# The opening of a windowed cross-attention: keys projected apart from values, one-hot rows made on ACT, dummy products on PE

## The chip, the cores and the metric

One core of a Trainium2 chip runs the whole program. The metric is the device time of one execution in microseconds (us), and lower is better. The engines are PE (TensorE, matrix products), DVE (VectorE), ACT (ScalarE), POOL (GpSimd) and SP (SyncE, which here only issues transfers). Each engine works through its own list of instructions in order; the lists are tied together by semaphores.

## The reference, cut to what matters

There are 8 batches of 512 tokens with 256 features, and as many context rows. Each token carries an index, and it attends, with 16 heads of 16 features, only to the context rows whose position differs from its index by at most one.

```python
q = split(rmsnorm(x_tokens, gamma_q) @ Wq.T)
kn = rmsnorm(ctx, gamma_kv)
k = split(kn @ Wk.T)
v = split(kn @ Wv.T)
mask = (jnp.abs(ctx_pos - ctx_index_per_token[:, :, None]) <= 1)[:, None]
scores = jnp.einsum('bhqd,bhkd->bhqk', q, k) / math.sqrt(hd)
w = jnp.square(jax.nn.relu(scores))
w = jnp.where(mask, w, 0.0)
denom = jnp.maximum(w.sum(-1, keepdims=True), EPS_DEN)
out = jnp.einsum('bhqk,bhkd->bhqd', w / denom, v)
return x_tokens + out @ Wo.T
```

## The kernel before

The program first looks at all indices. Where they all lie in 0 to 63, as in these inputs, each engine takes the branch `near()`, and only that branch matters here.

**Tables and gathers.** For a batch the kernel keeps a table in SBUF: for each of the three neighbours (`WIN` = 3) and each of 64 index values a row with 256 key features and 256 value features. Every fp32 operand is split into a high part and a low part, both in fp32r, so a projection is three products (`PARTS`). Of the table, partitions 0 to 63 hold the high parts and 64 to 127 the low parts. A tile is 128 tokens; `keys(g, s)` and `values(g, s)` gather its three key rows and three value rows by three matrix products each with a one-hot matrix (`onehot_near`), into `k_ps` and `v_ps`. The one-hot matrix of a batch is made from an outer product on PE (`spread(b)`) and a Relu on ACT (`make_onehot(b)`).

**Pairs.** The 32 tiles are handled in 16 pairs `g`. On PE a pair is: keys, values, (from pair 2 on the transposes of pair g-2), keys, values, in odd pairs the spread of the next batch, `query(g+1)`, in some pairs `kv_project(u)` for the context of batch u, and `project_out(g-2)`. DVE multiplies the gathered keys with the query (`product(g, s)`), adds up (`reduce(g)`), and turns the scores of the pair before into weights (`sums`, `bound`, `invert`, `normalize`). ACT copies the values out of PSUM (`values_copy(g, s)`), the query (`query_copy`), squares tokens, and makes the high parts. POOL weighs the values. `query(g)` waits for `pair_w`, the weights of pair g-2, because their scratch lies in the query's bank.

**The opening.** SP loads the indices, the context columns of batches 0 and 1, the gammas, `wkv`, the first token columns, `wq` and the index rows, in this order. PE runs four dummy products (`WARM` = 4, 128 columns in fp32), then the sums of squares of the context by 128 columns of ones. Then come the table's products of batch 0, 512 columns wide, keys and values together, into three banks (`first_products(j, which)`); the inverse root mean squares of the context rows are moved to the table's partitions with three small products (`shift`), and ACT and DVE write the high and low parts (`first_table_high`, `first_table_low`). DVE also makes the spread's rows (`spread_rows`). Only when the whole table stands does the gather of pair 0 begin. The six other batches' root mean squares (`ctx_norms(1, ...)`) are worked out on DVE during pair 0.

Of the kernel before, what the change touches and what calls it, by code (L numbers as in the profile page):

```python
# [10 lines left out]
F32 = mybir.dt.float32  # L11
F32R = mybir.dt.float32r
# [7 lines left out]
P = 128  # L20
# [4 lines left out]
WIN = 3  # L25
# [11 lines left out]
WARM = 4  # L37
# [39 lines left out]
def window_attention(nc, x_rows, x_cols, ctx_rows, ctx_cols, idx_cols, idx_all, gammas, wq, wkv, wo, out):  # L77
    with ExitStack() as stack:
# [30 lines left out]
        odd_i32 = sb("odd_i32", [P, 1], I32)  # L109
        odd_of = sb("odd_of", [P, 1])  # L110
# [4 lines left out]
        col_i32 = sb("col_i32", [P, P], I32)  # L115
        spread_st = sb("spread_st", [P, P], F32R)
        spread_mv = sb("spread_mv", [P, 2, S], F32R)
# [56 lines left out]
        spread_i32 = wv[:, 0, 0:2 * S].rearrange("p (h t) -> p h t", h=2).bitcast(I32)  # L174
# [16 lines left out]
        first_banks = (a_ps, o_ps, kv_ps)  # L191
# [49 lines left out]
        spread_step = sem("spread_step")  # L241
        spread_ready = sem("spread_ready")
# [9 lines left out]
        first_ready = sem("first_ready")  # L252
        first_high = sem("first_high")
# [90 lines left out]
        def _(sp):  # L344
# [115 lines left out]
        def _(pool):  # L460
            nc.gpsimd.memset(ones[:, :], 1.0).then_inc(ones_ready, 1)
            nc.gpsimd.iota(row_i32[:, :], pattern=[[0, 1]], base=0, channel_multiplier=1).then_inc(row_step, 1)
            nc.gpsimd.iota(col_i32[:, :].rearrange("p (u r) -> p u r", u=2), pattern=[[0, 2], [1, BLK]], base=0,
                           channel_multiplier=0).then_inc(col_ready, 1)
# [17 lines left out]
            def near():  # L482
# [92 lines left out]
        def _(act):  # L575
            act.wait_ge(ones_ready, 1)

            nc.scalar.activation(c_root[0:1, 0:1], ones[0:1, 0:1], ACT.Sqrt)

# [14 lines left out]
            def near():  # L594
# [25 lines left out]
                def first_table_high(j):  # L620
                    act.wait_ge(*((kv_ready, 1) if j == WIN - 1 else (first_ready, j + 1)))
# [71 lines left out]
                for j in range(WIN):  # L693
                    first_columns_high(j)
# [796 lines left out]
```

## Time and profile before

| | |
|---|---|
| time, median of 3 runs | 142.9 us (142.55 to 145.7) |
| the profiled execution's own time | 142.51 us |
| its span, first to last instruction | 139.4 us |
| PE busy | 123.0 us (88% of the span) |
| DVE busy | 103.6 us (74%) |
| ACT busy | 95.2 us (68%) |
| POOL busy | 87.5 us (63%) |
| mean granted clock of TensorE | 0.951 |

The span covers the kernel's instructions; 3.1 us of the execution's time lie outside it. Busy times are sums over the whole span and hide that the first 41 us run differently from the rest. A granted clock of 1.00 is 2.4 GHz, 0.50 is 1.2 GHz.

### The profile page before, as it was taken

The page shows a single profiled execution, that of the slowest core. Times are in us where ns is not written, and L with a number is a line of the kernel's source. Part 1 is how long each engine was busy: PE and PEld are TensorE (multiplying, and loading weights), DVE is VectorE, ACT ScalarE, POOL GpSimd, SP SyncE. Part 2 cuts the span into 40 slices and gives each one's busy share as a digit, 9 for nine tenths or more (in the row PEclk, how much of TensorE's full clock was granted, in tenths as well). Part 3 has the DMA queues.
Part 4 walks back from the last instruction along what each step waited for, and adds up shares of the span by engine and source line. Part 5 has one row for each costly group of instructions (what it writes and reads, how often), then busy time and mean ns, then how long its engine had stood idle before and what let it go on. Part 6 is the DMA issues. An engine that isn't in the chain of part 4 may idle for free.

```text
span 139.4 us, 2705 instructions
## 1 busy us (share of the span) xinstructions
PE 123.0 (88%) x884; PEld 111.4 (80%) x884; DVE 103.6 (74%) x186; ACT 95.2 (68%) x228; POOL 87.5 (63%) x61
## 2 busy tenths in 40 slices
PE   0949969839989999999999999999999999992980
PEld 0938649628778899889998989898989989991980
DVE  4563544997097979797979797979797896989660
ACT  4540485663595988798789878896989697782410
POOL 4126009238056597778968895989597987659720
PEclk9995599995599999999999999999999999999999
DMA  3892102386069571886278556826787020220224
GB/s 54 311 323 98 66 0 79 135 239 156 2 153 296 119 189 40 260 200 177 80 254 196 157 161 208 207 103 184 226 213 289 7 75 1 75 75 5 75 108 134
DMA packets 11085, 19.98 MB, mean 143 GB/s; under 512 B 1704, under 2 KB 2984, under 8 KB 11064
## 3 DMA queue, kind: packets, MB, share of 16 engines
q1 hardware_dynamic: 10920, 19.60, 48.1%
q8 instruction: 9, 0.15, 0.5%
q10 hardware_dynamic: 144, 0.13, 0.3%
q14 instruction: 12, 0.10, 0.2%
HBM read 10.03 MB, written 4.19 MB: 102 GB/s over the span
## 4 chain that ended last, share of the span: by engine, by line
PE 80%; DVE 8%; issue 3%; POOL 2%; ACT 2%; DMA 1%; DVEq 0%; POOLq 0%; ACTq 0%
PE q_ps L1227 17%; PE o_ps L1227 15%; PE a_ps L1306 11%; PE k_ps L1279 8%; PE kv_ps L1227 7%; PE v_ps L1279 7%; PE kv_ps L1257 2%; POOL wv L501 2%; PE kv_ps L1244 2%; PE a_ps L1244 2%; PE o_ps L1244 2%; DVE prod L966 1%; PE k_ps L1221 1%; PE k_ps L1236 1%; DMA idx_sb<-idx_all 1%
## 5 line engine op out<-in xcount | busy, mean ns | idle before, releaser
L501 POOL TENSOR_TENSOR wv<-v_sb,w_sb 128x1536 f32<-128x1536 f32 x15 | 42.3, 2819 | 6.3 <-DVE w_sb L956 4.9
L491 POOL TENSOR_TENSOR xT_hl<-xT,xT_hl 128x512 fp32r<-128x512 f32 x16 | 20.7, 1291 | 34.5 <-ACT xT_hl L631 34.5
L966 DVE TENSOR_TENSOR prod<-k_ps,q_sb 128x768 f32<-128x768 f32 x32 | 30.6, 956 | 10.2 <-PE k_ps L1279 9.2
L1227 PE MATMUL q_ps<-wq_hl,xT_hl 128*128 128x256 f32 x192 | 27.9, 296 | 0.2 <-DVE w_sb L956 0.2
L1227 PEld LDWEIGHTS q_ps<-wq_hl,xT_hl 128*128 128x128 f32 x192 | 24.9, 197 | 3.0 <-issue 2.5
L662 ACT ACTIVATE v_sb<-v_ps 128x768 f32<-128x768 f32 x31 | 25.1, 810 | 2.8 <-PE v_ps L1279 2.3
L974 DVE TENSOR_REDUCE score<-prod 128x96 f32<-128x1536 f32 x15 | 26.1, 1743 | 0.0
L1227 PE MATMUL o_ps<-wo_hl,aT_hl 128*128 128x256 f32 x180 | 24.0, 282 | 0.0
L1227 PEld LDWEIGHTS o_ps<-wo_hl,aT_hl 128*128 128x128 f32 x180 | 22.6, 188 | 0.7
L1279 PE MATMUL k_ps<-table,onehot 128*128 128x256 f32 x96 | 18.4, 300 | 4.4 <-DVE prod L966 3.0
L1306 PE MATMUL a_ps<-ident,wv 128*128 128x128 f32 x168 | 20.6, 272 | 0.0
L1306 PEld LDWEIGHTS a_ps<-ident,wv 128*128 128x128 f32 x168 | 18.6, 141 | 0.0
L1279 PEld LDWEIGHTS k_ps<-table,onehot 128*128 128x128 f32 x96 | 14.1, 194 | 5.4 <-DVE prod L966 3.5
L520 POOL TENSOR_TENSOR x_sb<-o_sb,x_sb 128x512 f32<-128x512 f32 x14 | 18.0, 1289 | 0.5 <-ACT o_sb L691 0.5
L645 ACT ACTIVATE q_sb<-q_ps 128x512 f32<-128x512 f32 x16 | 9.6, 599 | 11.5 <-PE q_ps L1227 11.5
L1279 PE MATMUL v_ps<-table,onehot 128*128 128x256 f32 x96 | 16.8, 283 | 0.0
L1279 PEld LDWEIGHTS v_ps<-table,onehot 128*128 128x128 f32 x96 | 13.8, 191 | 0.1
L671 ACT ACTIVATE x_sq<-x_sb 128x256 f32<-128x256 f32 x32 | 13.2, 413 | 0.0
L1227 PE MATMUL kv_ps<-wkv_hl,cT_hl 128*66 128x512 f32 x42 | 12.1, 428 | 0.0
L880 DVE SCALAR_TENSOR_TENSOR kv_lo<-kv_ps,c_rms,kv_hi 66x512 fp32r<-66x512 f32 x7 | 5.2, 745 | 7.7 <-ACT kv_hi L611 7.7
L631 ACT ACTIVATE xT_hl<-xT 128x512 fp32r<-128x512 f32 x16 | 9.9, 625 | 0.0
L986 DVE TENSOR_TENSOR aT_hl<-a_ps,aT_hl 128x512 fp32r<-128x512 f32 x14 | 9.5, 679 | 0.0
(108 smaller groups left out, 145.4 us busy)
## 6 DMA issues: line engine op xcount, KB each, us to landing
xT<-x_cols SPq DMA_DIRECT2D x16, 256.0 KB, 2.8
x_sb<-x_rows SPq DMA_DIRECT2D x8, 512.0 KB, 4.3
out<-x_sb SPq DMA_DIRECT2D x15, 256.0 KB, 2.9
table<-kv_hi SPq DMA_DIRECT2D x21, 128.0 KB, 2.5
table<-kv_lo SPq DMA_DIRECT2D x21, 128.0 KB, 2.5
o_sb<-wkv SPq DMA_DIRECT2D x1, 512.0 KB, 3.9
cT<-ctx_cols SPq DMA_DIRECT2D x1, 396.0 KB, 5.9
v_sb<-wq SPq DMA_DIRECT2D x1, 256.0 KB, 4.8
```

Source lines behind the costliest of these rows:

```text
L491: nc.gpsimd.tensor_tensor(xT_hl[:, g % 2, 1].rearrange("p s k t -> p (s k t)"), xT[:, g % 2].rearrange("p s k t -> p (s k t)"), xT_hl[:, g ...
L501: nc.gpsimd.tensor_tensor(wv[:, g % 2, :].rearrange("p (a d) -> p a d", d=HD), v_sb[:, g % 2, :].rearrange("p (a d) -> p a d", d=HD), w_sb ...
L520: nc.gpsimd.tensor_tensor(rows, o_sb[:, g % 2, :], rows, ALU.add).then_inc(pair_res, 1)
L631: nc.scalar.activation(xT_hl[:, g % 2, 0].rearrange("p s k t -> p (s k t)"), xT[:, g % 2].rearrange("p s k t -> p (s k t)"), ACT.Copy).the ...
L645: nc.scalar.activation(q_sb[:, g % 2, :], q_ps[:, :], ACT.Copy).then_inc(pair_q, 1)
L662: nc.scalar.activation(v_sb[:, g % 2, s * n:(s + 1) * n], v_win[:, 0:n], ACT.Copy).then_inc(tile_v_copied, 1)
L671: nc.scalar.activation(x_sq[:, :], x_sb[:, t, :], ACT.Square, scale=SQ_SCALE, accum_out=x_ss[:, g % 2, s:s + 1]).then_inc(x_squared, 1)
L966: nc.vector.tensor_tensor(prod[:, s, :].rearrange("p (j d) -> p j d", j=WIN), k_win[:, 0:WIN * D].rearrange("p (j d) -> p j d", j=WIN), q_ ...
L974: nc.vector.tensor_reduce(score[:, g % 2, :], prod[:, :, :].rearrange("p s n -> p (s n)").rearrange("p (a d) -> p a d", d=HD), AX.X, ALU.a ...
L1227: last = nc.tensor.matmul(to, columns[:, x, k, :], weights_hl[:, y, k, :], start=(n == 0 and k == 0), stop=(n == len(PARTS) - 1 and k == K ...
L1279: last = nc.tensor.matmul(to[:, j * D:(j + 1) * D], onehot_near[:, b % 2, i * P:(i + 1) * P], table[:, b, j, at:at + D], start=True, stop= ...
L1306: last = nc.tensor.matmul(to[:, k * P:(k + 1) * P], wv[:, slot, at + j * D + k * P:at + j * D + (k + 1) * P], ident[:, :], start=(j == 0), ...
```

## The change

It touches the opening and the first three pairs. The keys of batch 0 are projected first (256 columns for each of the three neighbours), and the values after them, partly behind the first gather of keys. The index rows of all batches are loaded once by ACT's queue, as is `wq`; ACT turns them into the squared and plain rows, and for every batch ACT makes a stationary matrix that picks that batch's row (`spread_columns`). ACT instead of POOL squares the first context. `wkv` is loaded right behind the indices. PE runs more dummy products: 8 in place of 4 at the start, 10 after the first sums of squares, 5 after `query(1)` and 8 after the spread in pair 1 (`keep_warm`). The orders of ACT, DVE, POOL and PE in pairs 0 to 2 are changed.

```diff
-WARM = 4
+WARM = 8
...
-        first_banks = (a_ps, o_ps, kv_ps)
+        first_keys = (a_ps[:, 0:D], o_ps[:, 0:D], kv_ps[:, 0:D])
+        first_values = (v_ps[:, 0, 0:D], v_ps[:, 1, 0:D], a_ps[:, D:2 * D])
+        shifted_ps = q_ps[:, 384:384 + WIN]
...
             sp.dma_start(idx_sb[:, :], idx_all).then_inc(idx_here, 16)
+            sp.dma_start(wkv_raw[:, :, :], wkv).then_inc(wkv_here, 16)
             sp.dma_start(cT[:, 0:AHEAD, :],
                          ctx_cols[0:AHEAD, 1].rearrange("b p k r -> p b (k r)")).then_inc(ctx_first, 16)
             sp.dma_start(gamma_sb[:, :, :], gammas).then_inc(wkv_here, 16)
-            sp.dma_start(wkv_raw[:, :, :], wkv).then_inc(wkv_here, 16)
             load_columns(0)
-            sp.dma_start(wq_raw[:, :, :], wq).then_inc(wq_here, 16)
-            sp.wait_ge(spread_zero, 1)
-            for n in range(2):
-                sp.dma_start(spread_i32[n:P:32, :, :],
-                             idx_cols.rearrange("(h q) s -> q h s", h=2)).then_inc(spread_here, 16)
...
-                square_context(0, AHEAD, ctx_first)
                 columns_low(0)
+                columns_low(1)
                 square_context(AHEAD, B, ctx_loaded)
-                columns_low(1)
                 split_wo()
...
+            act.dma_start(wq_raw[:, :, :], wq).then_inc(wq_here, 16)
+            for n in range(2):
+                act.dma_start(spread_i32[32 * n:32 * n + B, :], idx_cols).then_inc(spread_here, 16)
...
+                def spread_rows():
+                    act.wait_ge(spread_here, 32)
+                    act.wait_ge(spread_zero, 1)
+                    nc.scalar.activation(spread_mv[0:B, :], spread_i32[0:B, :], ACT.Square).then_inc(spread_ready, 1)
+                    nc.scalar.activation(spread_mv[32:32 + B, :], spread_i32[32:32 + B, :], ACT.Copy).then_inc(spread_ready, 1)
+
+                def spread_columns(b):
+                    act.wait_ge(spread_step, 6)
+                    if b >= 2:
+                        act.wait_ge(spread_done, b - 1)
+                    nc.scalar.activation(spread_st[:, b % 2, :], spread_row[:, :], ACT.Copy,
+                                         scale=batch_is[:, b:b + 1]).then_inc(spread_st_ready, 1)
+
+                act.wait_ge(ctx_first, 16)
+                nc.scalar.activation(cT_sq[:, 0:AHEAD, :, :].rearrange("p u k r -> p (u k r)"),
+                                     cT[:, 0:AHEAD, :].rearrange("p u n -> p (u n)"), ACT.Square).then_inc(cT_squared, 1)
                 for j in range(WIN):
                     first_columns_high(j)
+                ctx_sqrt(0, slice(0, AHEAD))
                 act.wait_ge(wkv_here, 32)
                 wkv_hi(0)
-                ctx_sqrt(0, slice(0, AHEAD))
-                context_root_square(0, slice(0, AHEAD))
                 wkv_hi(1)
                 columns_high(0)
+                context_root_square(0, slice(0, AHEAD))
+                wq_hi()
+                spread_rows()
+                spread_columns(0)
+                for j in range(WIN):
+                    first_keys_high(j)
+                make_onehot(0)
+                first_values_high(0)
+                columns_high(1)
                 context_high(1)
-                first_table_high(0)
-                wq_hi()
-                act.wait_ge(spread_step, 4)
-                make_onehot(0)
-                first_table_high(1)
-                first_table_high(2)
                 query_copy(0)
-                columns_high(1)
+                for j in range(1, WIN):
+                    first_values_high(j)
+                spread_columns(1)
 
                 for g in range(NP):
                     if g >= 3:
                         copy_out(g - 3)
                     if g + 2 < NP:
                         columns_high(g + 2)
+                    if g == 0:
+                        query_copy(1)
                     values_copy(g, 0)
                     square_tokens(g, 0)
                     if g >= 2:
                         attention_high(g - 2)
                     if g + 1 < NP:
                         values_copy(g, 1)
-                    if g == 0:
-                        ctx_sqrt(1, slice(AHEAD, B))
-                        context_root_square(1, slice(AHEAD, B))
                     if g % 2 == 1 and g // 2 + 1 < B:
                         make_onehot(g // 2 + 1)
-                    if g + 1 < NP:
+                    if g % 2 == 0 and 2 <= g // 2 + 1 < B:
+                        spread_columns(g // 2 + 1)
+                    if g + 1 < NP and g > 0:
                         query_copy(g + 1)
                     square_tokens(g, 1)
+                    if g == 1:
+                        context_root_square(1, slice(AHEAD, B))
                     u = made_in(g)
                     if u is not None:
                         kv_high(u)
                         if u + 1 < B:
                             context_high(u + 1)
                     rectify(g)
+                    if g == 0:
+                        ctx_sqrt(1, slice(AHEAD, B))
...
+                first_columns_low(0)
+                dve.wait_ge(squares_summed, 1)
+                ctx_variance(0, slice(0, AHEAD), k_win[0:ROWS, 0:AHEAD])
...
+                wq_low(0)
+                dve.wait_ge(shifted, 1)
+                nc.vector.tensor_copy(first_rms[:, :], shifted_ps).then_inc(first_rms_ready, 1)
+                wq_low(1)
                 for j in range(WIN):
-                    first_columns_low(j)
...
+                    first_keys_low(j)
                 context_low(1, 1)
...
+                product(0, 0)
                 for g in range(NP - 1):
-                    product(g, 0)
+                    if g > 2:
+                        product(g, 0)
                     if g >= 1:
+                        if g <= 2:
+                            context_step(g)
                         sums(g - 1)
...
                     product(g, 1)
                     if g == 0:
-                        dve.wait_ge(squares_summed, 2)
-                        ctx_variance(1, slice(AHEAD, B), a_ps[0:ROWS, AHEAD:B])
-                        spread_rows(1)
-                        for step in ctx_norms(1, slice(AHEAD, B)):
+                        for j in range(WIN):
+                            last = first_values_low(j)
+                        last.then_inc(lo_ready, 1)
+                    if g == 1:
+                        for step in ctx_norms(1, slice(AHEAD, B))[1:]:
                             step()
                     if g >= 2:
                         attention_low(g - 2)
                     reduce(g)
                     u = made_in(g)
-                    if u is not None:
-                        kv_low(u, u)
-                        if u + 1 < B:
-                            context_low(u + 1, u + 1)
+                    if g == 0:
+                        dve.wait_ge(squares_summed, 2)
+                        ctx_variance(1, slice(AHEAD, B), a_ps[0:ROWS, AHEAD:B])
+                        product(1, 0)
+                        ctx_norms(1, slice(AHEAD, B))[0]()
+                    elif g == 1:
+                        product(2, 0)
+                    elif u is not None:
+                        context_step(u)
...
+            def keep_warm(n, bank):
+
+                for _ in range(n):
+                    nc.tensor.matmul(bank[:, 0:P], ones[:, :], ones[:, :], start=True, stop=True)
+
+            keep_warm(WARM, v_win)
...
-                sum_squares(0, AHEAD, 0, k_win, P)
+                sum_squares(0, AHEAD, 0, k_win, 1)
+                keep_warm(10, v_win)
                 pe.wait_ge(wkv_high, KC)
-                for j in range(2):
+                for j in range(WIN):
                     pe.wait_ge(first_cT_split, j + 1)
-                    first_products(j, [0, 1])
+                    first_products(first_keys[j], j, 0, [0, 1])
+                pe.wait_ge(wkv_split, KC)
+                for j in range(WIN):
+                    first_products(first_keys[j], j, 0, [2]).then_inc(first_k_ready, 1)
...
+                first_products(first_values[0], 0, D, [0, 1, 2]).then_inc(first_v_ready, 1)
+                pe.wait_ge(first_rms_ready, 1)
                 spread(0)
-                pe.wait_ge(wq_split, 1)
+                pe.wait_ge(wq_split, KC)
                 query(0)
+                keys(0, 0)
+                first_products(first_values[1], 1, D, [0, 1, 2]).then_inc(first_v_ready, 1)
+                first_products(first_values[2], 2, D, [0, 1, 2]).then_inc(kv_ready, 1)
+                keys(0, 1)
+                query(1)
+                keep_warm(5, o_ps)
+                pe.wait_ge(lo_ready, 1)
+                values(0, 0)
+                sum_squares(AHEAD, B, 1, a_ps, 1)
+                kv_project(1)
+                values(0, 1)
                 pe.wait_ge(ident_ready, 1)
-                for g in range(NP):
+                for g in range(1, NP):
                     keys(g, 0)
                     values(g, 0)
-                    if g == 0:
-                        sum_squares(AHEAD, B, 1, a_ps, 1)
...
                     if g % 2 == 1 and g // 2 + 1 < B:
                         spread(g // 2 + 1)
+                    if g == 1:
+                        keep_warm(8, o_ps)
                     if g + 1 < NP:
                         query(g + 1)
```

## Rows read from the trace of the kernel before

**Rows 1.** Chain that ended last, 27 to 46 us: start, length (us), what.

```profile
...
34.77 2.57 PE kv_ps L1227 x6
...
41.13 1.67 PE q_ps L1227 x12
...
```

**Rows 2.** Stretches, PE alone: us, length, PE busy (instructions), granted clock, DMA share, GB/s.

```profile
...
7.20:9.20 2.00, 0.17 (x2) 1.00 0.98 322
9.20:10.60 1.40, 1.40 (x6) 1.00 1.05 309
10.60:17.50 6.90, 6.90 (x21) 0.51 0.23 76
...
19.50:20.80 1.30, 0.00 (x0) 1.00 0.00 0
...
27.40:30.20 2.80, 0.06 (x1) 1.00 0.90 276
...
31.10:38.00 6.90, 6.90 (x25) 0.51 0.36 88
...
41.10:130.00 88.90, 86.08 (x674) 1.00 0.52 151
...
```

**Rows 3.** Lines 1221 and 1236: durations (ns, min/median/max), first and last start (us).

```profile
L1221 PEld LDWEIGHTS k_ps<-ones x8: 287/333/333, 3.5 to 4.9; 128*128 128x128 f32 x8
...
L1236 PEld LDWEIGHTS a_ps<-ones,c_rows x24: 137/140/140, 21.5 to 22.9; 128*66 128x66 f32 x24
...
L1236 PEld LDWEIGHTS k_ps<-ones,c_rows x8: 183/236/237, 5.4 to 6.7; 128*66 128x66 f32 x8
...
```

**Rows 4.** Timeline of PE, 17 to 46 us: start, length (us), what.

```profile
...
20.81 0.59 PE L1279 MATMUL k_ps<-table,onehot 128*128 128x256 f32 x3 [1.37 <-DVE table L894]
...
21.60 1.54 PE L1236 MATMUL a_ps<-ones,c_rows 128*66 128x1 f32 x24
...
23.80 1.57 PE L1227 MATMUL q_ps<-wq_hl,xT_hl 128*128 128x256 f32 x12
...
31.13 0.79 PE L1257 MATMUL kv_ps<-spread_mv,spread_st 2*128 2x512 f32 x1
31.84 2.93 PE L1227 MATMUL q_ps<-wq_hl,xT_hl 128*128 128x256 f32 x12
...
```

**Rows 5.** Timeline of ACT, 2 to 31 us.

```profile
...
4.61 1.03 ACT L616 ACTIVATE table<-cT 128x256 fp32r<-128x256 f32 x3 [2.29 <-DVE path_flag L852]
6.20 0.72 ACT L585 ACTIVATE wkv_hl<-o_sb,gamma_sb 128x512 fp32r<-128x512 f32 x1 [0.55 <-DMA o_sb<-wkv]
...
24.00 0.81 ACT L662 ACTIVATE v_sb<-v_ps 128x768 f32<-128x768 f32 x1 [0.99 <-PE v_ps L1279]
...
26.60 0.41 ACT L671 ACTIVATE x_sq<-x_sb 128x256 f32<-128x256 f32 x1
...
27.00 0.67 ACT L611 ACTIVATE kv_hi<-kv_ps,c_rms 66x512 fp32r<-66x512 f32 x1
27.57 0.30 ACT L598 ACTIVATE cT_hl<-cT 128x132 fp32r<-128x132 f32 x1
28.47 0.26 ACT L651 ACTIVATE q_ps<-score 128x96 f32<-128x96 f32 x1 [0.59 <-DVE score L974]
...
28.90 0.62 ACT L631 ACTIVATE xT_hl<-xT 128x512 fp32r<-128x512 f32 x1
...
```

**Rows 6.** Timeline of DVE, 24 to 31 us.

```profile
...
26.22 0.16 DVE L908 TENSOR_TENSOR c_vr<-a_ps,c_var 66x6 f32<-66x6 f32 x1 [0.24 <-ACT a_ps L603]
...
26.69 1.74 DVE L974 TENSOR_REDUCE score<-prod 128x96 f32<-128x1536 f32 x1
...
29.21 0.95 DVE L966 TENSOR_TENSOR prod<-k_ps,q_sb 128x768 f32<-128x768 f32 x1
30.08 0.25 DVE L939 TENSOR_REDUCE q_ps<-w_raw 128x32 f32<-128x96 f32 x1
...
30.99 0.25 DVE L956 TENSOR_TENSOR w_sb<-w_raw,q_ps 128x96 f32<-128x96 f32 x1
...
```

More of the change, by code:

```diff
@@ L853, in _ @@
             dve.wait_ge(row_step, 3)
+            nc.vector.tensor_scalar(slope[:, :], group_of[:, :], 2.0, None, ALU.mult).then_inc(spread_step, 1)
+            nc.vector.tensor_scalar(offset[:, :], group_of[:, :], 1.0, -1.0, ALU.mult, ALU.add).then_inc(spread_step, 1)
+            dve.wait_ge(col_ready, 2)
+            nc.vector.tensor_scalar(batch_i32[:, :], batch_i32[:, :], 31, None, ALU.bitwise_and).then_inc(spread_step, 1)
+            nc.vector.scalar_tensor_tensor(one_less[:, :], row_of[:, :], minus_row[:, :], ones[:, 0:1], ALU.mult,
+                                           ALU.add).then_inc(spread_step, 1)
+            dve.wait_ge(spread_step, 4)
+            nc.vector.tensor_scalar(batch_is[:, :], batch_i32[:, :], 0.0, None, ALU.is_equal).then_inc(spread_step, 1)
+            for u in range(2):
+                last = nc.vector.tensor_scalar(spread_row[:, u * BLK:(u + 1) * BLK], col_i32[:, :], slope[:, :],
+                                               offset[:, :], ALU.mult, ALU.add)
+            last.then_inc(spread_step, 1)
             def ctx_variance(g, slots, sums):
@@ L863, in wkv_low, with wq_low @@
                                                wkv_hl[:, 0, k, :].bitcast(F32), ALU.mult, ALU.subtract).then_inc(wkv_split, 1)
-            def wq_low():
+            def wq_low(k):
                 dve.wait_ge(wq_high, 1)
-                for k in range(KC):
-                    last = nc.vector.scalar_tensor_tensor(wq_hl[:, 1, k, :], wq_raw[:, k, :], gq_sb[:, k:k + 1],
-                                                          wq_hl[:, 0, k, :].bitcast(F32), ALU.mult, ALU.subtract)
-                last.then_inc(wq_split, 1)
+                nc.vector.scalar_tensor_tensor(wq_hl[:, 1, k, :], wq_raw[:, k, :], gq_sb[:, k:k + 1],
+                                               wq_hl[:, 0, k, :].bitcast(F32), ALU.mult, ALU.subtract).then_inc(wq_split, 1)
             def context_low(u, slot):
@@ L1160, in other @@
                     wkv_low(k)
-                wq_low()
+                for k in range(KC):
+                    wq_low(k)
                 def body(b):
@@ L1217, in _ @@
             nc.tensor.matmul(q_ps[0:1, 0:1], outside[:, :], ones[:, 0:1], start=True, stop=True).then_inc(outside_summed, 1)
-            for _ in range(WARM):
-                nc.tensor.matmul(k_win[:, 0:P], ones[:, :], ones[:, :], start=True, stop=True)
+            def keep_warm(n, bank):
+                for _ in range(n):
+                    nc.tensor.matmul(bank[:, 0:P], ones[:, :], ones[:, :], start=True, stop=True)
+            keep_warm(WARM, v_win)
             def project(to, columns, weights_hl, which=range(len(PARTS))):
@@ L1238, in sum_squares, with first_products @@
                     last.then_inc(squares_summed, 1)
-                def first_products(j, which):
+                def first_products(to, j, at, which):
                     for n in which:
@@ L1243, in first_products @@
                         for k in range(KC):
-                            last = nc.tensor.matmul(first_banks[j][:, :], first_hl[:, x, j, k, :], wkv_hl[:, y, k, :],
+                            last = nc.tensor.matmul(to, first_hl[:, x, j, k, :], wkv_hl[:, y, k, at:at + D],
                                                     start=(n == 0 and k == 0),
```

118 lines of the change are left out of this document (56 added, 62 removed).

## The prediction

> **What bounds the kernel now.** I read the stretches first. From 41.1 to 130 us PE is busy for 86.08 of 88.90 us at the full clock [rows 2], so there every engine follows PE, and nothing of the change takes work out of that stretch. The chain of waits shows where it begins: `query(2)` ends at 34.77, and `query(3)` starts at 41.13 [rows 1], the last start that waited for another engine. So the question is when `query(3)` starts after the change; whatever moves it moves the end by as much.
>
> Ahead of it PE is cut up by waits. The stretches show three gaps: between 7.2 and 9.2 (0.17 busy in 2.00 us, so 1.83 idle), 19.5 to 20.8 (nothing in 1.30) and 27.4 to 30.2 (0.06 in 2.80). They also show what the granted clock did: it fell from 1.00 (2.4 GHz) to 0.51 (in effect 1.2 GHz) from 10.6 to 17.5, and again from 31.1 to 38.0, about 6.8 us each time; after the gap of 1.3 us it did not fall [rows 2]. The fall has a price in the timeline: a `query` of 12 products takes 1.57 us at the full clock and 2.93 at half [rows 4], 0.13 and 0.24 us a product. One more thing is to be read: weight loads of the first sums of squares took 236 ns around 6 us and 137 ns at 22 us [rows 3], so before 7 us PE runs at the lower clock although no fall is recorded there.
>
> **The change, part by part.** The sum goes from row to row, as times from the span's start.
>
> *Start.* A dummy product is two instructions; eight start between 3.5 and 4.9 [rows 3], so one dummy costs 0.4 us at the lower clock, 0.2 at the full one. Eight last from 3.5 to 6.8. The sums of squares shrink to one column: 24 such instructions take 1.54 us [rows 4], eight take 0.5, twice that at most at half; I take 0.8, to 7.6. Ten dummies follow, 2.0 us, to 9.6. Beside them: root and two `wkv` copies of 0.72 [rows 5] end at 9.5. So the first products start at 9.6 (9.2 before), without the gap of 1.83 us, and I take the clock as kept.
>
> Loads: `wkv` goes ahead of the context. The context was there when ACT began at 4.61; `wkv` was there at 6.20 [rows 5]. Behind it the context comes at about 6.2 at the latest; ACT squares it in about 0.4 (256 columns take 0.34, from three in 1.03 [rows 5]), in time for the 6.8 at which PE asks. That is nothing, or, if it lands a microsecond later, 0.8. ACT's three new transfer issues lie in the 2.29 us that it waits before 4.61 [rows 5], and 1.8 us more would still be covered by PE's dummies; SP loses three issues and a wait, and its later loads (token rows and columns, the rest of the context, `wo`) only come earlier. The constants on DVE end while it waits for ACT's first high part. POOL loses one square.
>
> *Keys of batch 0.* 18 products of 256 columns, 2.35 us, to 12.0; six shift products, between 0.4 (as the squares) and 0.8: 0.6, to 12.6; the root mean squares are on all partitions at 12.8. PE goes on with the values of j = 0 (0.8), the spread (0.35) and `query(0)` (1.6), to 15.3. Beside that ACT does `wq` (0.7) and the two index copies and the stationary (no row: between 0.30 and 1.2 each; 0.6 as its 512-column copies, 0.3 for the last) by 12.5, then three key copies of 0.34 and the one-hot rows (0.6), to 14.4. If the index copies cost double, `query(0)` still hides them. `keys(0, 0)` starts at 15.3, against 20.81 [rows 4]: 5.5 us ahead.
>
> *Pair 0.* On ACT one value copy (0.34), `columns_high(1)` (0.62), `context_high(1)` (0.30) and `query_copy(0)` (0.6) come behind the one-hot rows, to 16.3; the product (0.95 [rows 6]) ends at 17.2, and the remaining value products (1.6) at 17.3. `keys(0, 1)` to 17.7, `query(1)` to 19.3, five dummies to 20.3; DVE has the values' low parts at 20.0. Then values (0.4), the 24 squares (1.5), `kv_project(1)` (as many columns as a query, 1.55) and `values(0, 1)`, to 24.2.
>
> *Pair 1, where the gain goes.* `values(1, 1)` needs `values_copy(1, 0)`, and on ACT in front of it stand, after 24.4: `values_copy(0, 1)` 0.81, squares 0.40, `kv_high` 0.57, `context_high` 0.30, `rectify` 0.43, a short root 0.2, `columns_high(3)` 0.62 (durations, or distances of neighbouring starts, in [rows 5]): 3.3 us. So it starts at 27.7 and ends at 28.5. PE meanwhile has only `keys(1, 0)`, `values(1, 0)` and `keys(1, 1)`, done by 26.1. It stands still for 2.4 us. That is longer than the gap of 1.83 us after which the clock fell and the one of 1.3 after which it did not, and near the 2.8 after which it fell too [rows 2]. I therefore let it fall, for 6.8 us from somewhere between 27 and 28.5, to about 34. From 28.5: values 0.75, spread 0.7 [rows 4], eight dummies at 0.4, which is 3.2, to 33.15; 3.5 products of `query(2)` at half and 8.5 at full, 1.95, to 35.1. If the fall ends at 33.1 it is 34.75, if at 35.4 it is 35.75. DVE's new waits are covered here: it waits for the root at 27.2, behind which `kv_low(1)` (with the next context 0.86), the weights (1.16) and `product(1, 1)` stand [rows 6], done by 30.4.
>
> *From `query(2)` to `query(3)`.* The norms of the other batches now wait for a square that ACT does behind `query_copy(2)`, and `reduce(1)` waits behind them: copy 0.6, token squares 0.6, root square 0.2, three steps 0.47 (26.22 to 26.69), reduce with `kv_low` and `context_low` 2.52 (26.69 to 29.21), product 0.87, weights 1.16, a hop of 0.1 [rows 6]: 6.5 us, against 6.36 between the two rows of [rows 1]. PE's own work there is shorter.
>
> *Sum.* `query(2)` ends at 35.1 instead of 34.77, and the way on is 0.15 longer: 0.5 us late. The profiled execution took 142.5 us (span 139.4 and 3.1 outside), so 143.0. The median of the runs lies 0.4 above that execution; the range takes that in. Later in the run ACT's `spread_columns`, six of 0.3, lie in its waits for PE.
>
> **A rule that speaks for the other way.** The Trainium skill (TensorE: Matmul & The Clock Gate, section Why this matters for your kernels) asks for gaps of PE below about 3 us to avoid a drop in the middle of a kernel. By it the gap of 2.4 us costs no clock. The trace does not agree: 1.83 us stood ahead of the fall at 10.6 [rows 2]. What it would give is the first rival.
>
> **The rivals.**
> *The clock is kept in pair 1.* For it: the gap is a little shorter than 2.8, and the three gathers lie in front of it. Then values 0.4, spread 0.35, dummies 1.6, `query(2)` 1.6: 32.45, 2.3 ahead, less 0.15: 140.4.
> *The gap is short.* If ACT gets through its seven pieces faster than added up, and PE stands for no more than the 1.3 us after which the clock did not fall, 1.1 us of the line above go: 139.2 or 139.3; I take 139.2. Against it: before, ACT worked through the same pieces at these distances.
> *The clock falls in the opening, as before (the dummies do not do what they are for).* It decides whether the stretch up to 10.6, now filled with dummies, holds the clock; against it, the gap that stood ahead of the old fall is gone. From 10.6 on: 10 key products 2.5, shift 1.2, values 1.45, spread 0.7, then `query(0)` 2.1, to 18.5, 3.2 later than above; `values(1, 1)` at 31.7, and the second fall, as late as the old one: 0.75, 0.7, 3.2, and 2.3 for `query(2)`, to 38.65. That is 3.9 later, and 0.15: 146.6, slower than before.
>
> **How the numbers follow.** Chances: fall in pair 1 0.50 (143.0, with its bounds and the loads' 0.8 some 142.5 to 144.3); clock kept 0.25 (140.4); short gap 0.13 (139.2); fall in the opening 0.12 (146.6). A measurement of this kernel tells about 2% from no change, that is 140.0 and 145.8 around 142.9. The short gap and a part of the kept clock lie below: 0.20. The fall in the opening and a little more lies above: 0.13. Between them 0.67. The range goes from 139.3 to 145.2.
>
> **What would show it.** In the profile after: first key products near 9.6 and `keys(0, 0)` near 15.3 at a clock of 1.00 without a break; PE idle before `values(1, 1)` at 26 to 28.5, released by `values_copy`; a stretch of 0.5 behind it; `query(2)` ending near 35, `reduce(1)` behind the norms, `query(3)` near 41.6; from there the same 98 us. The prediction is wrong if the clock stays at 1.00 after 20 us, if it falls before 17, or if PE's wait in pair 1 is not ACT's.

## The result, and the profile after

The change is faster: the ratio of after to before is 0.968, with a 95% interval from 0.9644 to 0.9717 (median of four 140.57 us, before 144.17). Predicted was no change (143.0 us). The ratio compares executions within 1.5% of the fastest of the same kernel, and of 15 executions of the unaltered kernel after, 7 took 137.6 to 138.3 us at a mean granted clock of 1.00 and 8 took 141.5 to 144.4 us at a lower one, which it leaves out; so the rows of after are here from a profile of the first kind (run e11, 137.71 us, span 136.0), with the first profile (144.2 us, span 142.5) beside it where the two differ.

The kernel before spreads as well. Its 35 executions on record, these four and those beside the experiments, took 139.6 to 145.7 us (median 142.6), and six of them lie at 139.6 to 140.1, none of these among the four. The 15 of the change took 137.6 to 144.4 us (median 141.5), and beside e11 the ratio was 0.982. So 0.968 is the largest gain of these readings; lowest against lowest the change gains 2.0 us (1.4%), median against median 1.1 us.

The timeline of PE in the kernel after (run e11): start, length, what it did; in brackets the idle time in front and what ended it.

```profile
3.52 3.78 PE L1277 MATMUL v_ps<-ones 128*128 128x128 f32 x16
7.09 0.78 PE L1294 MATMUL k_ps<-ones,c_rows 128*66 128x1 f32 x8
7.74 2.48 PE L1277 MATMUL v_ps<-ones 128*128 128x128 f32 x20
9.97 0.71 PE L1302 MATMUL a_ps<-wkv_hl,table 128*128 128x256 f32 x4
...
15.22 0.53 PE L1335 MATMUL k_ps<-table,onehot 128*128 128x256 f32 x3
...
18.43 0.62 PE L1335 MATMUL k_ps<-table,onehot 128*128 128x256 f32 x3 [1.23 <-DVE prod L1004]
...
26.76 0.62 PE L1335 MATMUL k_ps<-table,onehot 128*128 128x256 f32 x3
29.09 0.62 PE L1335 MATMUL v_ps<-table,onehot 128*128 128x256 f32 x3 [1.71 <-ACT v_sb L674]
29.55 0.39 PE L1314 MATMUL kv_ps<-spread_mv,spread_st 128*128 128x512 f32 x1
29.78 1.95 PE L1277 MATMUL o_ps<-ones 128*128 128x128 f32 x16
31.48 1.68 PE L1285 MATMUL q_ps<-wq_hl,xT_hl 128*128 128x256 f32 x12
...
39.68 1.67 PE L1285 MATMUL q_ps<-wq_hl,xT_hl 128*128 128x256 f32 x12 [0.72 <-POOL xT_hl L496]
...
46.73 0.39 PE L1314 MATMUL kv_ps<-spread_mv,spread_st 128*128 128x512 f32 x1
46.96 1.60 PE L1285 MATMUL q_ps<-wq_hl,xT_hl 128*128 128x256 f32 x12
48.40 1.60 PE L1285 MATMUL o_ps<-wo_hl,aT_hl 128*128 128x256 f32 x12
...
```

The same kernel's stretches, PE alone, with the columns of [rows 2]:

```profile
27.30:29.10 1.80, 0.09 (x2) 1.00 0.37 88
29.10:33.20 4.10, 4.10 (x33) 1.00 0.78 190
39.70:130.00 90.30, 87.51 (x704) 1.00 0.49 150
```

The rows answer those of before one by one. The first key products start at 9.97, `keys(0, 0)` at 15.22 (before 20.81 [rows 4]), `values(1, 1)` stands 1.71 us for ACT's value copy, and the clock stays at 1.00 behind that wait. `query(2)` takes 1.68 us (before 2.93 [rows 4]) and ends at 33.16; `query(3)` starts at 39.68 (before 41.13 [rows 1]). The six spreads of the dense stretch now multiply by weights of 128 rows (`128*128` in the line) instead of 2 rows (`2*128`).

The profile at 144.2 us is longer in four places: in the opening (2.0 us up to the first key products), from `values(1, 1)` to `query(3)` (1.6), in pair 3 (1.1, where the trace's chain runs over a transfer of the table), and at the end (1.5). The stretches of PE in it:

```profile
29.30:31.10 1.80, 0.08 (x2) 1.00 0.39 91
32.00:35.40 3.40, 3.40 (x19) 0.51 0.68 196
131.00:134.40 3.40, 3.40 (x19) 0.50 0.20 77
```

The wait before `values(1, 1)` is the same, and a stretch at 0.51 follows it; another at 0.50 follows PE's wait of 2.78 us at the end. Its timeline also shows that the opening ran longer at the lower level (20 dummy instructions in 4.17 us, against 2.48 above):

```profile
8.00 4.17 PE L1277 MATMUL v_ps<-ones 128*128 128x128 f32 x20
11.93 0.71 PE L1302 MATMUL a_ps<-wkv_hl,table 128*128 128x256 f32 x4
...
31.07 0.62 PE L1335 MATMUL v_ps<-table,onehot 128*128 128x256 f32 x3 [1.72 <-ACT v_sb L674]
31.52 0.39 PE L1314 MATMUL kv_ps<-spread_mv,spread_st 128*128 128x512 f32 x1
31.76 3.35 PE L1277 MATMUL o_ps<-ones 128*128 128x128 f32 x16
34.76 1.98 PE L1285 MATMUL q_ps<-wq_hl,xT_hl 128*128 128x256 f32 x12
...
43.25 0.96 PE L1285 MATMUL q_ps<-wq_hl,xT_hl 128*128 128x256 f32 x6 [0.72 <-POOL xT_hl L496]
```

Where the 4.8 us between the two profiled executions (142.51 and 137.71) went:

| piece | before | after (e11) | difference |
|---|---|---|---|
| start of `query(3)` | 41.13 | 39.68 | 1.45 |
| from there to the end of the span | 98.27 | 96.32 | 1.95 |
| outside the span | 3.11 | 1.71 | 1.40 |

Only the first line is what the prediction looked at. The second and third are gains that it set to nothing.

### The profile page after: what moved, and what is told of

Read it like the earlier page. It is cut to its first block, busy times and chain, and to the rows that moved or that the text cites. A ratio compares the mean times of both kernels' runs of the same rounds, so it can differ in the third digit from the quotient of the medians.

```text
span 142.5 us, 2872 instructions
## 1 busy us (share of the span) xinstructions
PE 126.1 (89%) x956; PEld 119.8 (84%) x956; DVE 103.0 (72%) x190; ACT 98.3 (69%) x242; POOL 87.8 (62%) x61
## 4 chain that ended last, share of the span: by engine, by line
PE 58%; DVE 5%; DMA 3%; POOL 2%; issue 2%; SPq 1%; ACT 1%; DVEq 0%; POOLq 0%; ACTq 0%
PE o_ps L1285 15%; PE q_ps L1285 12%; PE a_ps L1362 10%; PE k_ps L1335 6%; PE v_ps L1335 6%; PE kv_ps L1285 4%; DMA table<-kv_lo 3%; POOL wv L506 2%; PE k_ps L1362 1%; DVE score L1012 1%; PE kv_ps L1362 1%; DVE prod L1004 1%; PE kv_ps L1314 1%; SPq L381 1%; DVE kv_lo L929 1%
## 5 line engine op out<-in xcount | busy, mean ns | idle before, releaser
L496 POOL TENSOR_TENSOR xT_hl<-xT,xT_hl 128x512 fp32r<-128x512 f32 x16 | 21.7, 1354 | 40.8 <-ACT xT_hl L643 40.8
L1285 PE MATMUL q_ps<-wq_hl,xT_hl 128*128 128x256 f32 x192 | 26.5, 287 | 0.7 <-POOL xT_hl L496 0.7
L1285 PE MATMUL o_ps<-wo_hl,aT_hl 128*128 128x256 f32 x180 | 25.4, 292 | 0.0
L1285 PEld LDWEIGHTS o_ps<-wo_hl,aT_hl 128*128 128x128 f32 x180 | 23.9, 197 | 0.7
L1335 PE MATMUL v_ps<-table,onehot 128*128 128x256 f32 x96 | 17.6, 291 | 2.3 <-ACT v_sb L674 2.3
L1335 PEld LDWEIGHTS k_ps<-table,onehot 128*128 128x128 f32 x96 | 13.6, 189 | 3.9 <-DVE prod L1004 3.6
L1285 PE MATMUL kv_ps<-wkv_hl,cT_hl 128*66 128x512 f32 x42 | 10.9, 394 | 0.0
L703 ACT ACTIVATE o_sb<-o_ps 128x512 f32<-128x512 f32 x14 | 8.3, 596 | 2.7 <-PE o_ps L1285 2.3
```

What stands on the lines that cost most here:

```text
L496: nc.gpsimd.tensor_tensor(xT_hl[:, g % 2, 1].rearrange("p s k t -> p (s k t)"), xT[:, g % 2].rearrange("p s k t -> p (s k t)"), xT_hl[:, g ...
L1285: last = nc.tensor.matmul(to, columns[:, x, k, :], weights_hl[:, y, k, :], start=(n == 0 and k == 0), stop=(n == len(PARTS) - 1 and k == K ...
L1335: last = nc.tensor.matmul(to[:, j * D:(j + 1) * D], onehot_near[:, b % 2, i * P:(i + 1) * P], table[:, b, j, at:at + D], start=True, stop= ...
```

## The experiments

All times are in us. "Outside" is the profiled execution's time less its span. Ratios are against the kernel before on the same chip; e1 has none, and e7 and e8 are single executions.

| run | what is run | times | ratio [95%] | profile: time, outside | start of `query(3)` |
|---|---|---|---|---|---|
| e1 | the change, unaltered | 137.63 to 142.08 | | 141.62, 1.72 | |
| e2 | the change without its added dummies | 139.99 to 141.39 | 0.999 [0.990, 1.009] | 140.19, 1.69 | 40.20 |
| e3 | the change without the 8 dummies of pair 1 | 137.82 to 141.46 | 0.981 [0.972, 0.990] | 141.46, 1.76 | 41.53 |
| e4 | the old order with dummies | 139.72 to 140.95 | 0.996 [0.987, 1.004] | 140.09, 3.29 | 36.08 |
| e5 | the change, dummies ahead of `values(1, 1)` | median 138.57 | 0.985 [0.975, 0.995] | 137.76, 1.76 | 38.18 |
| e6 | e5 with 4 opening dummies for 10 | 137.39 to 139.14 | 0.987 [0.976, 0.998] | 139.14, 1.74 | |
| e7 | before, three loads on ACT's queue | 147.15 | | 147.15, 1.45 | |
| e8 | before, 16 more ACT instructions never run | 139.87 | | 139.87, 1.77 | 38.54 |
| e9 | e4 with e8's 16 | 137.05 to 139.27 | 0.980 [0.967, 0.992] | 138.18, 1.78 | 36.33 |
| e10 | e9 with dummies before the last transposes | 136.47 to 137.68 | 0.973 [0.964, 0.982] | 136.49, 1.69 | 36.23 |
| e11 | the change, unaltered | median 139.86 | 0.982 [0.967, 0.997] | 137.71, 1.71 | 39.68 |
| e12 | e5 with dummies before the last transposes | 135.72 to 139.36 | 0.971 [0.955, 0.987] | 135.72, 1.72 | 37.72 |

**What the dummies do, and whether the new order is what gains.** One theory puts the gain down to the clock, held by the dummies; its rivals put it down to the new order, or to work outside PE's stretch.

> The changed kernel as it is, for a profile of a run whose clock stays at 1.00 (runs of 138.0 to 138.3 us had that, runs of 143.0 to 144.2 did not). Theory C (the clock: the gain is that the two stretches of 6.8 us at half clock are gone, and the new order is worth little by itself): time near 138.2, no row below 1.00 before the end, keys(0, 0) near 15 us and query(3) between 37 and 39.5. Theory O (the order: the earlier gather and the shorter DVE and ACT queues make the gain): the same time, but the way from keys(0, 0) to query(3) shorter than the 20.3 us of before by more than what a full clock saves there (1.4 for query(2), 1.2 for kv_project(2)).

e1 is the change as it is. Its profile has the wait of pair 1 and a fall again:

```profile
32.00:35.40 3.40, 3.40 (x19) 0.50 0.70 199
```

Its times run from 137.63 to 142.08, as those of the first comparison did; three of the four are 141.62 or more. As this profile is not one of a kept clock, it does not decide between the two theories.

> The changed kernel with 4 dummy products at the start and none of the three later groups. Theory C: the clock falls near 10.6 us and again in pair 1, and the time is back at 142 to 145. Theory O: the time stays at 138.2 or drops by up to 2 us, since 27 dummy products are gone.

```diff
-WARM = 8
+WARM = 4
...
-                keep_warm(10, v_win)
...
-                keep_warm(5, o_ps)
...
-                    if g == 1:
-                        keep_warm(8, o_ps)
```

Without the added dummies nothing is left that can be told from no change (0.999); neither theory's time came (142 to 145, or 138.2 and less). Its stretches show two falls, in pair 1 and at `query(3)`:

```profile
29.90:33.20 3.30, 3.25 (x14) 0.50 0.77 197
40.10:43.40 3.30, 3.20 (x14) 0.50 0.82 237
```

As e2 keeps the shorter dense stretch and the lower time outside the span, together 3.35 us of the table above, the new order without dummies, measured against the executions of before beside it, loses about as much in the opening and by these falls. In the same runs only one of the four executions of e1 is below those of e2; the other three (141.62 to 142.08) are above them.

> The changed kernel without the 8 dummy products behind the spread of pair 1. Theory C: PE's idle time in pair 1 grows no longer, but less work follows it; the clock falls there, query(2) and kv_project(2) run at half: 140 to 141.5. Theory O, or dummies that are only delay: query(2) starts 1.6 us earlier and the time is 136.6 to 138.2.

```diff
-                    if g == 1:
-                        keep_warm(8, o_ps)
```

The 8 dummies of pair 1 stand behind the wait that they would have to bridge. Without them the profile falls in the same place (32.4 to 35.7 at 0.50) and again at the end, and the other three times, 137.82 to 138.55, are those of the change. `query(2)` starts 1.01 us behind `values(1, 1)` without them (31.20 to 32.21) and 2.39 behind it with them (29.09 to 31.48 in e11). That 1.4 us does not show in the times, and the mean clocks give a likely reason: it is 0.987 to 0.988 in the three, and 1.00 in the change's executions near 138. By that the three hold a stretch at half of some 3.4 us (an estimate: 0.0125 of 136.3 us, doubled), and such a stretch cost 1.5 us where it came at the end (e5 against e11). Where it lies in the three is not on record. So equal times do not show that the 8 do nothing.

> The kernel before in its own order, with 8 dummy products behind the first sums of squares and 11 ahead of keys(1, 1) in pair 1, where PE stood idle for 1.8 and 2.8 us. Theory C: no row at 0.5 before the end, the products and the spread of 10.6 to 17.5 take 3 us less, query(2) and kv_project(2) 2.6 us less: 137.5 to 139.5. Theory O: 142 to 143, as before.

```diff
                 sum_squares(0, AHEAD, 0, k_win, P)
+                keep_warm(8, v_win)
...
+                    if g == 1:
+                        keep_warm(11, o_ps)
...
                     keys(g, 1)
```

The old order with 19 dummies (8 behind the first sums of squares, 11 ahead of `keys(1, 1)`) keeps the clock through the opening and starts `query(3)` at 36.08, 3.6 us before the change does at a kept clock. PE's stretches:

```profile
24.00:28.00 4.00, 3.20 (x29) 1.00 0.93 269
38.00:124.00 86.00, 82.92 (x647) 1.00 0.53 151
124.50:127.80 3.30, 3.30 (x18) 0.50 0.21 79
```

Yet the time is hardly better than before (0.996), and above the 137.5 to 139.5 of theory C: 3.29 us are still outside the span, the dense stretch is the long one, and the clock falls in the last transposes, behind the 2.8 us in which PE waits for POOL's last weighting. That is a cost that no theory had. So the new order is not what gains ahead of `query(3)`: as the change has it, that product comes 3.6 us later, and 2.1 later with the dummies of pair 1 in another place (e5, below).

**The wait of pair 1, filled.** If the fall follows from that wait, dummies in front of it instead of behind must remove it.

> The changed kernel with the dummy products of pair 1 ahead of values(1, 1), 7 in the place of 8, where PE stood idle for 1.7 us. Theory P (the fall in pair 1 follows from the idle time in front of values(1, 1), and dummies behind it come too late): no fall in pair 1 in any run, and query(2) starts 1.8 us earlier than with the dummies behind; every run at or below 137.6, and 136 if the way to query(3) follows. Theory R (the fall there depends on something else): runs at 141 to 142 remain.

```diff
                     keys(g, 1)
+                    if g == 1:
+                        keep_warm(7, o_ps)
                     values(g, 1)
...
-                    if g == 1:
-                        keep_warm(8, o_ps)
```

The timeline of e5:

```profile
27.11 1.72 PE L1277 MATMUL o_ps<-ones 128*128 128x128 f32 x14
28.98 0.62 PE L1335 MATMUL v_ps<-table,onehot 128*128 128x256 f32 x3 [0.16 <-ACT v_sb L674]
30.00 1.67 PE L1285 MATMUL q_ps<-wq_hl,xT_hl 128*128 128x256 f32 x12 [0.16 <-POOL xT_hl L496]
...
38.18 1.07 PE L1285 MATMUL q_ps<-wq_hl,xT_hl 128*128 128x256 f32 x7 [0.72 <-POOL xT_hl L496]
```

The wait shrinks from 1.71 to 0.16, `query(2)` runs at the full clock, and `query(3)` comes 1.5 us earlier than in e11. The span is the same 136.0, because this execution falls in the last transposes instead (their 12 instructions take 2.82 us, against 1.53). Of 10 times (136.92 to 141.96, median 138.57) nine are above the 137.6 that was expected, and one is still at 141.96. This profile alone does not show that filling took the fall away: its clock rose as early as in e11 (20 dummy instructions in 2.48 us), and e11 kept the clock with the wait unfilled. The count speaks for it: with this wait filled (e5, e6, e12) one execution of 20 is above 140.1 us; of the change, eight of 15 are above 141.5.

> The same with 4 instead of 10 dummy products behind the first sums of squares. Where the clock rises late (11.5 us in the profile of the change), the 10 took 4.2 us, and the first key products started at 11.9 although wkv was ready at 9.8. Theory P: 6 fewer dummies bring the first products up to 2 us earlier in such runs, and 0 to 0.4 us in others, without a fall in the opening: 0.5 to 1.5 us below the run with 10. Theory R: the clock falls in the opening, and the time is 3 us higher.

```diff
-                keep_warm(10, v_win)
+                keep_warm(4, v_win)
```

This was to show whether the opening's dummies matter once the wait is filled. For that the times tell nothing apart: they overlap with e5's. The profile tells more. Its clock rose late (the first four key instructions took 1.22 us, against 0.71 in e11), and with the wait filled it stays at 1.00 through pair 1. The fall came later, at `query(3)` (39.70 to 43.00 at 0.50), behind waits of 0.90 and 0.72 us.

**The time outside the span.** It went from 3.11 to 1.71. Two edits of the kernel before tell apart what can do that: ACT issuing the loads of `wq` and the index rows, or ACT's program being longer.

> The kernel before with only the loads of wq and of the index rows moved from SP's queue to ACT's. The time outside the span was 3.1 to 3.3 us in the kernel before and with dummies in it, and 1.7 us in the change and its variants. Theory Q (the use of ACT's queue early in the program takes 1.4 us off what lies outside the span): the execution's time is 1.7 us above its span. Theory S (it is where the code of some engine ends): 3.1 us remain. The span itself: 139 to 140 by both.

```diff
-            sp.dma_start(wq_raw[:, :, :], wq).then_inc(wq_here, 16)
-            sp.wait_ge(spread_zero, 1)
-            for n in range(2):
-                sp.dma_start(...)
...
+            act.dma_start(wq_raw[:, :, :], wq).then_inc(wq_here, 16)
+            act.wait_ge(spread_zero, 1)
+            for n in range(2):
+                act.dma_start(...)
```

1.45 us outside, but the loads also lengthen ACT's program, so this run alone decides nothing. Its time, 147.15, is spoiled by the clock: after PE stood from 7.5 to 10.4, the first products ran at half until 19.3, and another fall came in pair 1.

```profile
7.50:10.40 2.90, 0.01 (x1) 1.00 1.06 343
10.40:19.30 8.90, 8.84 (x24) 1.00 0.15 46
33.00:39.80 6.80, 6.80 (x24) 0.50 0.41 100
```

(The clock column shows 1.00 in the middle row, where no fall is on record; its products show half: its timeline has 6 products of 512 columns in 2.61 us at 17.0, and in 1.54 us at 27.4.)

> The kernel before with 16 more ACT instructions in the branch that these inputs never take: only the length of ACT's program changes, by about what the change adds to it. Theory S (the end of ACT's program lies so that one more piece of code must be fetched behind the span): the time outside the span drops from 3.1 to 1.7 us. Theory Q, or another engine's program: 3.1 us remain.

```diff
                 act.wait_ge(wkv_here, 32)
+                for _ in range(16):
+                    nc.scalar.activation(c_root[0:1, 0:1], ones[0:1, 0:1], ACT.Copy)
```

These 16 instructions stand in ACT's branch for other indices, which these inputs never take: the program that runs is that of before, and only its length on ACT differs. The view of the cores:

```profile
core 0: 138.1 us, clock 0.975
```

139.87 less 138.1 is 1.77 us outside, as in the change, against 3.11. So the length of ACT's program is enough to move the time outside the span by 1.3 us. One execution would be little, but others agree: the 31 executions of before beside the experiments have 2.84 to 3.41 us outside and the four of e4 3.02 to 3.29, while the twelve of e9 and e10 below, which have the order and dummies of e4 and these 16 instructions, have 1.68 to 1.78. What in that length does it (where the program's end falls, or how it is fetched) was not told apart.

**The pieces put together.** If clock, length of program and order are separate terms, the old order with dummies and the longer program should reach the change's time, and dummies in the wait at the end should take the last fall away.

> The kernel before in its own order with the 19 dummy products (8 behind the first sums of squares, 11 ahead of keys(1, 1)) and the 16 ACT instructions in the branch that is not taken; nothing else of the change. Theory T (the change is worth what its dummies keep of the clock, 2.6 us of the span, and where ACT's code ends, 1.4 us outside it; its order is worth 0.4 or less): 138.2 to 138.7, the same as the change where its clock stays up, with 1.7 us outside the span. Theory O (the order counts): 140 as with the dummies alone.

e9 is e4 with the 16 instructions of e8. Outside 1.78, `query(3)` at 36.33, median 138.36 of six executions from 137.05 to 139.27: the change's time of 138, without its order.

> The same with 11 more dummy products ahead of the last pair of transposes, where PE waits 2.8 us for POOL; with the 19 dummies the profile had a stretch of 3.4 us at half clock right behind that wait. Theory T: without that stretch 1.5 us less, 136.7 to 137.2. If the dummies there only lie in the way: 138.2 to 139.

```diff
+                pe.wait_ge(lo_ready, B)
+                pe.wait_ge(onehot_made, B)
+                keep_warm(11, kv_ps)
                 transpose_sum(NP - 2, kv_ps)
```

PE's stretches of e10:

```profile
24.00:29.00 5.00, 4.60 (x38) 1.00 0.90 252
38.00:130.00 92.00, 91.67 (x725) 1.00 0.50 146
```

Its timeline at the last transposes:

```profile
120.73 2.62 PE L1224 MATMUL kv_ps<-ones 128*128 128x128 f32 x22
123.68 1.53 PE L1311 MATMUL kv_ps<-ident,wv 128*128 128x128 f32 x12 [0.33 <-POOL wv L501]
```

The last transposes still start when POOL is done, but at the full clock (1.53 us; 2.57 in e4), and no fall is left. Six executions lie within 136.47 to 137.68, median 136.56. It is the steadiest kernel of this study and has the lowest median, with the change at 139.86 on the same chip in the same runs.

> The changed kernel unaltered once more, for its spread on the same chip as the others. Theory T: two groups of runs, 137.6 to 138.4 where the clock stays up, and 141.5 to 144 where it falls in pair 1.

e11 is the change unaltered, again. Its six times go from 137.71 to 144.39. Its profile is the one shown first: no fall at all.

> The changed kernel with 7 dummy products ahead of values(1, 1) in the place of the 8 behind, and 11 ahead of the last pair of transposes. With the first of these alone the runs went from 136.9 to 142.0, and a profile had its only fall at the end. Theory T: the end's fall gone as well, 136 to 137 where the clock rises early, up to 138.5 where it rises late; no run above 139.5.

e12 is e5 with e10's three lines. Its best time, 135.72, is the lowest of all runs, and on its page every slice but the last has the full clock; but the times reach 139.36 (median 137.99). The change with both waits filled can be a little quicker than e10 and is less steady.

## Why the prediction was wrong

**Right: the schedule up to pair 1, in part by luck.** In e11 the first key products, put at 9.6, came at 9.97; `keys(0, 0)` at 15.3, came at 15.22; from the first products to `values(1, 1)` 18.9 us, measured 19.12 (e11) and 19.14 (first profile). The wait before `values(1, 1)` was ACT's value copy, as said, though shorter: 1.71 us, and 0.55 before `values(1, 0)`, for the 2.4. Two errors partly cancel here. `keys(0, 1)` was put at 17.3 and started at 18.43, behind a wait of 1.23 us for DVE's product, which the low part of the next context (1.28 us from 16.10) had held up on DVE; and ACT's seven pieces took 2.91 us (25.34 to 28.25), not 3.3. From the end of `query(2)` to `query(3)` 6.5 us, measured 6.52 and 6.51. In both profiles the late steps are POOL's token split and DVE's weights together, behind the norms that wait for ACT's square, so the step that the change put behind `query_copy(2)` costs what was worked out. The last rival, a fall in the opening, is in no profile of the unaltered change; but that the clock is there from about 7 us on, which the prediction took from before, holds in e11 alone: in the first profile the dummies ran at half to the end, and the first key products came at 11.93 (e1: 11.82).

**The step that failed first: "I therefore let it fall".** The prediction ordered idle times by length (1.3 kept, 1.83 and 2.8 lost) and let 2.4 us decide. The length does not decide here. 1.72 us came ahead of a fall in the first profile, in e3 and in e2; 1.71 us in e11 and no fall. Between equal waits the opening differs: in e11 the 20 dummy instructions took 2.48 us, in the first profile 4.17, so the clock's rise came at another point of the program. It was late in e1 and e3 too (4.21 and 4.29 us), and there the fall came again. In these four profiles the fall in pair 1 goes with the late rise; more the runs do not show of what decides. The Trainium skill (TensorE: Matmul & The Clock Gate, section What's actually happening) says that the activity is counted in a window that runs on its own and does not start with the kernel; that is in keeping with a rise and falls that move between executions of one kernel, but no run here sets where in that window a program begins. The rule on gaps of the Trainium skill (TensorE: Matmul & The Clock Gate, section Why this matters for your kernels), weighed in the prediction, agrees with e11 and not with the first profile and e2. So the case at 143.0 exists, and the first profile goes through it: the wait, the fall, `query(2)` to 36.74 (put at 35.1), 6.51 us to `query(3)`. That its 144.2 us lie near 143.0 is in part luck: the opening was 2.3 us late and the clock fell once more at the end, while the fall in pair 1 lasted 3.4 us for the 6.8 and 1.4 us outside the span were gone. The comparison rests on executions of the other case, the rival "the clock is kept in pair 1", to which the prediction gave 0.25 and 140.4 us.

**The two terms that were mis-sized.** That rival came out at 137.71, 2.7 below its 140.4:

- "From there the same 98 us": 96.32. The spread was costed at nothing. Before, a product with 2 rows of weights ran in the dense stretch:

```profile
47.84 0.52 PE L1279 MATMUL v_ps<-table,onehot 128*128 128x256 f32 x3
48.29 0.49 PE L1257 MATMUL kv_ps<-spread_mv,spread_st 2*128 2x512 f32 x1
48.71 1.68 PE L1227 MATMUL q_ps<-wq_hl,xT_hl 128*128 128x256 f32 x12
50.22 1.57 PE L1227 MATMUL o_ps<-wo_hl,aT_hl 128*128 128x256 f32 x12
```

The starts of values, spread, query and output projection lie 0.45, 0.42 and 1.51 us apart; in e11 (46.38, 46.73, 46.96, 48.40) 0.35, 0.23 and 1.44. That is 0.36 us for a spread. The weight loads (PEld) show where it goes. Before, then in e11:

```profile
48.28 0.18 PEld L1257 LDWEIGHTS kv_ps<-spread_mv,spread_st 2*128 2x128 f32 x1
48.70 1.47 PEld L1227 LDWEIGHTS q_ps<-wq_hl,xT_hl 128*128 128x128 f32 x12 [0.24 <-issue]
...
46.62 0.19 PEld L1314 LDWEIGHTS kv_ps<-spread_mv,spread_st 128*128 128x128 f32 x1
46.77 1.58 PEld L1285 LDWEIGHTS q_ps<-wq_hl,xT_hl 128*128 128x128 f32 x12
```

The load itself takes as long with 2 rows as with 128 (0.18 and 0.19 us). With 2 rows it starts only with its own product (48.28, 48.29), and the first load of the query with the query's first product (48.70, 48.71); with 128 rows the two start 0.11 and 0.19 us ahead of their products. From one odd pair's query to the next it shows as 13.30 us before (41.13 to 54.43) and 12.97 after (39.68 to 52.65), and six of these make 2.0 us. No experiment undid the spread alone, but every profile has these spreads: away from the start and the end the same way is 13.24 to 13.33 us in before, e4, e8 and e10, and 12.96 to 13.00 in e1, e2, e5, e11 and e12. The old order, e10, keeps the long form (134.8 less 36.23 is 98.57).
- "3.1 outside": 1.71. e8 shows this term by itself.
- The other way, `query(3)` came at 39.68 where that rival put 38.98: `values(1, 1)` started 0.6 late (0.4 of it from the first key products), and from there to the end of `query(2)` it took 4.07 us instead of 3.95.

Together: 140.4 − 1.95 − 1.40 + 0.7 = 137.75.

**What the gain is made of.** Between the two profiled executions 1.4 us are the length of ACT's program, 2.0 the shape of the spread, and 1.45 the clock less what the new order costs. The third term hangs on which execution of before is taken. e8 runs the program of before, and its clock falls once ahead of `query(3)`, for half as long as in [rows 2]:

```profile
29.80:33.20 3.40, 3.40 (x15) 0.51 0.73 174
```

There `query(3)` starts at 38.54, 1.14 us ahead of the change in e11; against such an execution only the first two terms gain. With the clock kept, the old order has `query(3)` at 36.08 (e4), the new one at 39.68 (e11). What the dummies are worth to the change shows in its lowest times alone (137.63 in e1, 139.99 in e2); the order is not needed for them (e9, e10).

**Left open.** What sets in each execution where the clock rises; where the clock fell in those of e3 that have no profile; what about ACT's program length acts on the time outside. Not tried: e10 with the change's spread, which by the 2.0 us above would be near 134.5 (an estimate).

## What to carry to other kernels

Before a prediction rests on a clock that falls or holds, look at several executions of the kernel before, and for a row that holds after as long a wait: if one does and one does not, both times belong in the forecast, and the version to prefer is the one that leaves PE no such wait at all, at the end of the kernel too (six executions of e10 differ by 1.2 us, of the change by 6.7). A product of few weight rows in a dense stretch, and the part of the time that lies outside the span, are terms of their own; look at both before setting them to nothing. A new order should be tried apart from the fillers that came with it.

## What the runs showed of the hardware

- In one and the same kernel a wait of 1.7 us was followed by a stretch at 0.51 in the first profile and by none in e11. The stretches at half lasted 3.4 us in the first profile, 6.9 in before [rows 2] and 6.8 in e7.
- PE worked without a break from 10.4 to 19.3 us in e7 and stayed at half the whole time; the granted clock on record gives no sign of it ahead of the first rise, only the durations do.
- A product with 2 rows of weights holds up the next one by 0.42 us, one with 128 rows and as many columns by 0.23; the loads take 0.18 and 0.19 us, but the first starts with its own product, the second 0.11 us ahead of it.
- 16 ACT instructions that are never executed took 1.3 us off the time outside the span (3.11 to 1.77).
- PE's wait of 2.8 us at the end was followed by a stretch at half in e4 and e5 (transposes in 2.57 and 2.82 us), in the first profile, e3, e7, e8 and e9, and by none in before, e1, e2, e6 and e11 (1.53 us behind the same wait). With 11 dummies in it, e10 and e12 have none.
